# Mask products of the local attention layers on one half of the array's rows each

## The diff under test

The stationary matrix of the mask's products, `identb`, is replaced by `spreadb`. The product for half `e` takes rows 64e to 64e+63 of it and of the mask, so that it contracts over 64 rows instead of 128, and has its 128 output rows as before. `spread` is a table from the host which copies the mask's row of a lane to every output row that has the same mask: in each half of the rows, lanes 0 to 31 hold the first window, and lanes 32 to 63 serve the windows after it. The host writes the table of the first tile into both halves. One more small table is loaded at the start, and the wait on the tables goes from 48 to 64.

```diff
-        identb = sb("identb", [P, P], BF16)
+        spread = sb("spread", [P, P])
+        spreadb = sb("spreadb", [P, P], BF16)
...
                 for e in range(2):
-                    pe.matmul(PS[:, BS + e, 0:SW], identb[:], maskb[:, 0 if tile == 0 else 1, :],
+                    r = QD * e
+                    pe.matmul(PS[:, BS + e, 0:SW], spreadb[r:r + QD, :], maskb[r:r + QD, 0 if tile == 0 else 1, :],
                               start=True, stop=False)
...
-            v.wait_ge(tables, 48)
-            v.tensor_copy(identb[:], ident[:]).then_inc(zeroed, 1)
+            v.wait_ge(tables, 64)
+            v.tensor_copy(spreadb[:], spread[:]).then_inc(zeroed, 1)
...
-    first = off | ((j < 0) & (np.arange(P)[:, None] < WIN))
+    lane = np.arange(P) % (2 * WIN)
+    first = off | ((j < 0) & (lane[:, None] < WIN))
+    h["spread"] = ((lane[:, None] == np.arange(P)[None, :]) |
+                   ((lane[:, None] >= WIN) & (np.arange(P)[None, :] >= 2 * WIN) &
+                    (lane[:, None] % WIN == np.arange(P)[None, :] % WIN))).astype(f)
```

More of the change, by code:

```diff
@@ L722, in _ @@
             HALF = D // 2
-            for dst, name in ((amask, "amask"), (rotc, "rotc"), (rots, "rots")):
+            for dst, name in ((amask, "amask"), (spread, "spread"), (rotc, "rotc"), (rots, "rots")):
                 sp.dma_start(dst[:], t[name]).then_inc(tables, 16)
@@ L832, in _ @@
                 step(k)
-            sp.wait_ge(tables, 48)
+            sp.wait_ge(tables, 64)
         @block.tensor
```

## What the kernel has to compute

```python
mask = (it < jb) | (it > jb + w) | (jb == -1)
sim = jnp.einsum('bhwie,bhwje->bhwij', bq, bk2) * QK_SCALE
sim = jnp.where(mask, -jnp.finfo(sim.dtype).max, sim)
attn = jax.nn.softmax(sim, -1)
out = jnp.einsum('bhwij,bhwje->bhwie', attn, bv2)
```

## Baseline

| | before |
|---|---|
| time, median of 3 runs | 2814.61 us (2813.85 to 2816.0) |
| the profiled execution's own time | 2811.84 us |
| its span | 2810.1 us |
| TensorE busy | 2499.2 us (89%) |
| TensorE weight loads | 1476.3 us (53%) |
| VectorE busy | 1984.2 us (71%) |
| ScalarE busy | 1625.9 us (58%) |
| GpSimd busy | 1066.5 us (38%) |

### One profiled run, no edit

The page is one execution under the profiler, slowest core; times in us unless marked ns, Lnnn a source line. Parts: engine busy times, 40 slices in busy tenths (PEclk is TensorE's granted clock), DMA queues, the critical chain, the costliest instruction groups (busy, mean ns, idle before and its releaser), DMA issues. The chain is left out here.

```text
span 2810.1 us, 87887 instructions
## 1 busy us (share of the span) xinstructions
PE 2499.2 (89%) x34392; PEld 1476.3 (53%) x34392; DVE 1984.2 (71%) x4520; ACT 1625.9 (58%) x3993; POOL 1066.5 (38%) x1263
## 2 busy tenths in 40 slices
PE   6686686999999999999999999999999849789897
PEld 3233233666666666666666666666666515354453
DVE  3654656878887787788888887878777627465564
ACT  3223224776777777777677777777777625344353
POOL 1110114655555555555555555555555400000000
PEclk9798798999999999999999999999999959999999
DMA  1000003222322232223222222222222110000000
GB/s 58 0 0 0 0 0 83 58 51 63 71 52 58 55 74 53 56 55 77 57 54 53 69 64 56 55 62 70 50 55 51 39 31 1 4 0 4 0 4 4
DMA packets 200384, 115.67 MB, mean 41 GB/s; under 512 B 31888, under 2 KB 191248, under 8 KB 199760
## 3 DMA queue, kind: packets, MB, share of 16 engines
q1 hardware_dynamic: 200016, 110.53, 16.6%
HBM read 23.29 MB, written 1.05 MB: 9 GB/s over the span
## 5 line engine op out<-in xcount | busy, mean ns | idle before, releaser
L1150 POOL TENSOR_TENSOR qka<-qkc,qks 128x512 f32<-128x512 f32 x384 | 487.3, 1269 | 486.4 <-DVE qks L1203 486.4
L1157 POOL TENSOR_TENSOR qkr<-qka,rnc 128x512 f32<-128x512 f32 x384 | 412.1, 1073 | 57.5 <-POOL rnc L1154 1.0
L848 PE MATMUL PS<-wqkv,xst 128*128 128x512 f32 x768 | 394.8, 596 | 19.4 <-DMA xst<-X 17.6
L1060 ACT ACTIVATE oT<-PS 128x256 f32<-128x256 f32 x384 | 148.2, 386 | 365.5 <-PE PS L943 365.5
L1196 DVE TENSOR_TENSOR qkc<-PS,rc 128x512 f32<-128x512 f32 x384 | 263.4, 686 | 120.5 <-ACT qksq L1027 116.9
L869 PEld LDWEIGHTS PS<-vv,pT 64*32 64x32 f32 x9216 | 128.4, 106 | 306.3 <-issue 303.3
L1203 DVE TENSOR_TENSOR qks<-PS,rs 128x256 f32<-128x256 f32 x768 | 286.5, 415 | 0.0
L1209 DVE TENSOR_REDUCE ssr<-qksq 128x8 f32<-128x512 f32 x384 | 259.4, 676 | 0.0
L882 PE MATMUL PS<-ident,qkr 128*128 128x128 f32 x1536 | 251.9, 286 | 1.9 <-DVE qks L1203 1.9
L1033 ACT ACTIVATE qkT<-PS 128x512 f32<-128x512 f32 x384 | 228.1, 594 | 19.0 <-PE PS L882 18.5
L1027 ACT ACTIVATE qksq<-PS 128x512 f32<-128x512 f32 x384 | 223.1, 581 | 12.6 <-PE PS L848 12.4
(11 more groups left out here) (248 smaller groups left out, 4862.2 us busy)
## 6 DMA issues: line engine op xcount, KB each, us to landing
vv<-vrow SPq DMA_DIRECT2D x768, 65.0 KB, 2.1
vv<-vrow SPq DMA_DIRECT2D x576, 32.5 KB, 1.9
wqkv<-in_wqkv SPq DMA_DIRECT2D x24, 384.0 KB, 3.6
xst<-X SPq DMA_DIRECT2D x192, 32.0 KB, 1.9
fx<-XA SPq DMA_DIRECT2D x48, 128.0 KB, 2.8
vv<-vrow SPq DMA_DIRECT2D x192, 16.2 KB, 1.8
wog<-in_wo SPq DMA_DIRECT2D x24, 128.0 KB, 2.9
w<-in_w SPq DMA_DIRECT2D x6, 341.0 KB, 3.0
```

Of the source, the lines that this page charges most:

```text
L848: pe.matmul(PS[:, BQK[u % 2], :], xst[:, tile, :], wqkv[:, g, 0:2 * GW], start=True, stop=True).then_inc(qk_mm, 1)
L1150: pool.tensor_tensor(qka[:, slot], qkc[:, slot], qks[:, slot], ALU.add).then_inc(add_done, 1)
L1157: pool.tensor_tensor(qkr[:, slot].rearrange("p a h d -> p (a h) d"), qka[:, slot].rearrange("p a h d -> p (a h) d"), rnc[:, slot].unsqueez ...
```

## Forecast, written ahead of the run

The prediction took TensorE to bound the local layers: 0.08 us for one more shape change less 0.05 from overlap, +0.03 x 384 = +12 us, gave 2826 us, range 2792 to 2844.

## On the chip

Change in run time: +0.63%.

| | before | after |
|---|---|---|
| time, median of 6 runs each | 2813.01 us (2811.88 to 2816.0) | 2831.11 us (2827.49 to 2835.15) |
| ratio | 1 | 1.0063, 95% interval 1.005 to 1.0076 |
| the profiled execution's own time | 2811.84 us | 2833.97 us |
| first to last start of the score products | 460.8 to 2239.2 us | 464.6 to 2258.2 us |

The kernel became 0.63% slower, 18.1 us by the medians. In the profiled executions the stage of the local layers, measured by its score products, grew from 1778.4 to 1793.6 us, by 15.2 us or 0.040 us in each of 384 steps. These two executions differ by 22.1 us; the other 6.9 us lie outside the stage, 3.8 ahead of it and 3.1 behind.

The account below looks back on a forecast made before the run.

Parts of the forecast that it names:

- TensorE sets the pace: Local layers: TensorE busy about 484 of every 500 us, so what it saves or spends goes nearly whole into the end.
- One more change of shape is paid: Mask pair of 64 rows by 128 columns, between transposes and scores: one extra array shape change per step, about 0.08 us.
- The overlap saves 0.05 us: The two mask products on different rows run together; of the 0.06 us between their starts, 0.05 goes per step.
- The sum: Per step of the local layers, 0.08 us paid less 0.05 saved: +0.03 x 384 = +12 us, so 2826 us.
- The other side: At the mask pair, shape excess still paid once per step, overlap gains 0.06 x 384 = 23 us; faster by over 0.2%: 0.33.
- The new table counts for little: At the kernel's start, loading a table of 64 kB more counts for little; no time given.

## Looking back

### Why the prediction was right, and where its sizes were off

The main cause: the 64x128 pair stands between 128x128 transposes and 64x32 scores, so TensorE changes shape twice there instead of once, and each change costs about 0.09 us in every one of 384 steps. The overlap that the halves allow gives back only about half of that. The forecast put the chance of a slower kernel at 0.47, and its range held a time for a faster one too, so the time alone would not have told the mechanisms apart; the runs with one and two more changes of shape do.

- **TensorE sets the pace, so what it loses goes into the end.** Right. It is busy for about 484 of every 500 us in the stage before and after, at a granted clock of 1.00. From the transposes before the mask products to the group after the scores, a step takes 0.898 us instead of 0.847 (sums of the medians over the steps). The median times of the kernels give 18.1 / 384 = 0.047 us for a step, the profiled stage 0.040, so most of the 0.051 goes into the end. Its waits for other engines stayed as they were: 52.0 us between 500 and 2,200 us before, 50.8 after.
- **One more change of shape is paid, put at 0.08 us.** Right in kind, a little small. The time follows the number of changes. With a 128-row and then a 64-row product (one change more than before, no overlap) the kernel took 2848.02 us, 34.95 more than before; with a 64-row and then a 128-row product (two changes more) 2882.96 us, 69.89 more. Either way one change costs 35 us, 0.091 us per step; by the profiled stage alone it is 0.088 and 0.094.
- **The overlap saves 0.05 us.** About right. With both products on 64 rows the time is 2831.11 us, which has the same number of changes as 128 rows and then 64 (2848.02 us) but an overlap: 16.9 us less, 0.044 us per step. In the trace the two products start almost together, where they stood 0.06 apart.
- **The sum, +0.03 x 384 = +12 us.** Measured were 18.1 us. The runs put its terms at 0.091 and 0.044, which is no second test of the 18 us, as the 0.044 is itself a difference to the measured time. The terms were mis-sized by 0.011 and 0.006, and the 0.08 missed by more: it was read from starts printed to 0.01 us, where the medians over the steps give 0.205 - 2 x 0.056 = 0.093 for the same place. A second place in the same trace, the 512-column product before the small ones, had shown 0.09, and the sum went by the lower. The forecast of 2826 us also counted from 2814.61 us, the median of three runs; that of six is 2813.01.
- **The other side, 2792 us, if only a change of columns or only one of rows costs anything.** Ruled out. Between 128x128 and 64x128 only the rows change: the mask products start 0.31 to 0.32 after the transposes instead of 0.21 to 0.22, and within a mixed pair 0.15 or 0.16 apart instead of 0.06. Between 64x128 and 64x32 only the columns change, and the scores start 0.16 after the start of the pair, against 0.07 after that of mask products in their own 64x32 shape. That this step isn't a wait for the numbers just written is shown by scores that start afresh and leave the mask out: 2831.56 us, with the same 0.16.
- **The new table counts for little.** Right: with the table in place and both products on all 128 rows the kernel took 2813.06 us, a ratio of 0.9999 to the kernel before.

What a change of shape does inside the array isn't told apart here. The trace shows the weights of the first 64-row product loaded only when that product starts, after 0.17 us without a load, where the 128-row weights were loaded 0.11 ahead of their product. A load of those 64-row weights lasts 0.093 us in the mean, about what a change costs. A load that no longer hides behind the products before it and an array that must first run empty would both look like this, and no run parts them.

The Trainium skill, page "TensorEngine Tiling (Array Packing)", section "Key Properties", says that changing the tiling mode drains TensorE, while going to another tile of the same mode doesn't. These traces agree that a change costs, with 0.09 us for each and none seen between 128x128 transposes and 128x128 mask products; that the array is empty meanwhile they don't show. The same page's section "Theoretical Speedup" has up to 2x for a small dimension of at most 64, which the contraction is here; yet the pair went from 0.20 to 0.16 us and the way into it from 0.22 to 0.31, so this place lost.

### What to carry to other kernels

Count the changes of array shape along TensorE's program before cutting a product into row or column tiles: here each cost 0.09 us, and two short products of 128 columns had only 0.044 us to gain by running side by side. Giving the products their neighbours' very shape is no promise either, as eight small ones in the scores' shape showed: with them the kernel took 2837.06 us against 2813.07 before. Whether longer products would repay the change was not tested. Read such a cost by the distances of starts, since the change's group got cheaper in busy time (83.0 us against 100.3) and showed no idle time on TensorE's products.

### What the runs showed that was not expected

With eight mask products in the scores' own 64x32 shape, the change into the scores went away (they started 0.07 us after the first of the eight), and yet the scores took 0.54 us instead of 0.43 to the next group, and the kernel 2837.06 us, more than with the 64x128 pair. Scores that didn't add to the mask took the same 0.54. So small products right behind others on the same tiles lose about 0.11 us here. The start times show where: in the medians over the steps the 27th of the 32 score records starts 0.24 us after the first, against 0.22 before, but the last 0.39, against 0.28. Most of the loss lies in the last five records, and no run shows its cause.
